# A two-layer transformer kernel on eight cores: the feed-forward network in two halves with silu by tanh, the stacked keys prepared in another order, and the experts' down projections loaded later

**Profile.** The page is one execution under the profiler, slowest core; times in us unless marked ns, Lnnn a source line. Parts: engine busy times, 40 slices in busy tenths (PEclk is TensorE's granted clock), DMA queues, the critical chain, the costliest instruction groups (busy, mean ns, idle before and its releaser), DMA issues.

```text
span 327.5 us, 5958 instructions; the slowest of 8 cores (318.4 to 327.5 us)
## 1 busy us (share of the span) xinstructions
PE 304.3 (93%) x2420; PEld 240.9 (74%) x2420; DVE 188.9 (58%) x330; ACT 181.6 (55%) x280; POOL 89.7 (27%) x111
## 2 busy tenths in 40 slices
PE   7599999999999999999998999798799999798886
PEld 3387678888999999999997977466567788574362
DVE  1678988796758768454653426787834353104261
ACT  2477679887633342433424458667758888550141
POOL 2068899887810000000000010024560300002000
PEclk9789999999999999999999999999799999789999
DMA  5968009952400300000000630033999979940000
GB/s 71 330 252 269 2 13 285 308 213 34 151 1 2 64 2 0 2 0 19 16 2 0 210 64 0 10 138 78 211 226 220 216 193 262 217 93 0 0 2 6
DMA packets 23893, 34.26 MB, mean 105 GB/s; under 512 B 7285, under 2 KB 18874, under 8 KB 22970
## 3 DMA queue, kind: packets, MB, share of 16 engines
q1 hardware_dynamic: 23866, 33.88, 39.4%
HBM read 26.50 MB, written 0.03 MB: 81 GB/s over the span
## 4 chain that ended last, share of the span: by engine, by line
PE 81%; DVE 9%; DMA 3%; ACT 3%; issue 2%; POOL 1%; SPq 1%; POOLq 0%; DVEq 0%; ACTq 0%
PE ps L1664 17%; PE ps L1939 6%; PE ps L1959 5%; PE ps L1633 5%; PE ps L1634 5%; PE ps L1635 5%; PE ps L1613 4%; PE ps L1611 4%; PE ps L1612 4%; DMA wk<-in_L_xattn_Wk 3%; PE ps L1547 2%; PE ps L1591 2%; PE ps L2103 1%; PE ps L1696 1%; PE ps L1575 1%
## 5 line engine op out<-in xcount | busy, mean ns | idle before, releaser
L824 ACT ACTIVATE p_sb<-s_sb,shift 128x1024 f32<-128x1024 f32 x32 | 36.8, 1151 | 57.2 <-DVE s_sb L1105 57.2
L1664 PEld LDWEIGHTS ps<-ctx_nat,p_sb 128*128 128x128 f32 x512 | 61.8, 191 | 4.1 <-ACT p_sb L824 1.7
L1664 PE MATMUL ps<-ctx_nat,p_sb 128*128 128x129 f32 x512 | 62.6, 275 | 1.1 <-ACT p_sb L824 1.1
L1105 DVE TENSOR_TENSOR s_sb<-ps,k_stats 128x1024 f32<-128x1024 f32 x32 | 39.2, 1224 | 36.1 <-PE ps L1613 32.4
L1116 DVE TENSOR_REDUCE k_stats<-sq 128x4 f32<-128x512 f32 x64 | 43.2, 685 | 6.3 <-ACT sq L812 5.3
L666 POOL TENSOR_TENSOR k_stats<-k_stats,neg_half 128x16 f32<-128x16 f32 x16 | 46.4, 2902 | 1.3
L812 ACT ACTIVATE sq<-ps 128x512 f32<-128x512 f32 x64 | 38.2, 599 | 9.8 <-PE ps L1635 4.7
L969 ACT ACTIVATE xb_p<-ps,xb_shift 128x1024 f32<-128x1024 f32 x32 | 34.2, 1117 | 9.4 <-PE ps L1959 4.6
L1633 PE MATMUL ps<-wk_hi,ctxT_hi 128*128 128x512 f32 x64 | 28.9, 452 | 4.7 <-DVE wk_lo L1084 4.7
L1611 PE MATMUL ps<-q_hi,ctxT_hi 128*128 128x512 f32 x64 | 27.9, 435 | 0.0
L1635 PE MATMUL ps<-wk_hi,ctxT_lo 128*128 128x512 f32 x64 | 26.0, 406 | 0.0
(11 more groups left out here) (393 smaller groups left out, 515.1 us busy)
## 6 DMA issues: line engine op xcount, KB each, us to landing
xb_kT<-xb_khi SPq DMA_DIRECT2D x16, 256.0 KB, 5.5
mo_gate<-in_L_ffn_gate_proj SPq DMA_DIRECT2D x4, 896.0 KB, 15.0
mo_up<-in_L_ffn_up_proj SPq DMA_DIRECT2D x4, 896.0 KB, 12.8
mo_down<-in_L_ffn_down_proj SPq DMA_DIRECT2D x4, 896.0 KB, 19.8
wq<-in_L_xattn_Wq SPq DMA_DIRECT2D x2, 1024.0 KB, 12.7
wo<-in_L_xattn_Wo SPq DMA_DIRECT2D x1, 2048.0 KB, 20.2
w<-in_L_ffn_w SPq DMA_DIRECT2D x2, 1024.0 KB, 10.0
xb_kT<-xb_klo SPq DMA_DIRECT2D x8, 256.0 KB, 5.8
```

Source lines behind the costliest of these rows:

```text
L1105: dve.tensor_tensor(s_sb[:, i % 2, :, :].rearrange("p c (h s) -> p c h s", h=G), ps[:, score_bank(i):score_bank(i) + 2, :].rearrange("p c ...
L1664: last = pe.matmul(at, p_sb[:, i % 2, t, h * S:(h + 1) * S], ctx_nat[:, c, 0:C + 1], start=first and h % 2 == 0, stop=(c2 == NC // 2 - 1 a ...
```

**Starting point.**

| what | us |
|---|---|
| median of the timed runs (lowest, highest) | 326.06 (325.89, 333.42) |
| the profiled execution's own time | 329.26 |
| its span on the slowest core (core 1) | 327.5 |
| spans of the eight cores, 0 to 7 | 318.4, 327.5, 318.9, 325.4, 324.9, 323.8, 320.6, 320.5 |
| mean granted clock of TensorE, cores 0 to 7, share of full speed | 0.995, 0.974, 0.995, 0.99, 0.989, 0.989, 0.985, 0.991 |

**Reference program.**

```python
# layer 0, feed forward (bitlinear158: RMS norm, rows rounded to 8 bits, ternary weights)
h = jax.nn.silu(bitlinear158(x, w1, b1))          # 256 -> 1024
h = jax.nn.gelu(h, approximate=False)
h = layer_norm(h, ln_g, ln_b)
x = x + bitlinear158(h, w2, b2)                   # 1024 -> 256
# layer 1, cross attention, 16 heads of 16, 2048 keys (the last 16 apart)
q = _ln((x @ Wq + bq).reshape(b, s1, H, HD), qn_w, qn_b)
k = _ln(k, kn_w, kn_b)
p = softmax(q @ k^T * HD ** -0.5);  ctx = p @ v
# layer 1, attention of one head, then 16 experts, the best 4 of each row
act = jax.nn.silu(x @ gate_proj) * (x @ up_proj)
out = act @ down_proj
```

**Modification.** The inner stream of 1024 is worked on in two halves of 512. ScalarE's Silu gives way to a Tanh and a product with 1 + tanh on VectorE, halved in the Gelu's scale. The clip of the rounded values is done where the transposed values leave PSUM, by VectorE, in place of ScalarE's copies. ScalarE takes over the products with the masks for the keys' reciprocals (`k_columns`). The last blocks of keys are spread and normalised behind the second product, in another order of banks. The keys' third and fourth blocks are normalised inside and behind the second quantisation. The moves of the first eight heads' keys go out four heads at a time, each with its own count on a semaphore; the load of `mo_up[3]` stands ahead of the other heads' moves, not behind them, and `mo_down` waits for 30 pairs of units' scores where it waited for 16.

```diff
                 sp.wait_ge(M["xb_k_high"], (t + 1) * TBLOCKS)
-                for j, n in ((0, 0), (2, 1), (0, 1), (2, 0), (0, 2), (2, 3), (0, 3), (2, 2)):
-                    if t == 0 and n == 2 and j == 0:
-                        sp.wait_ge(M["ff_normed"], B)
-                    quadrant(j, xb_khi[t], n)
-                sp.wait_ge(M["xb_k_low"], (t + 1) * TBLOCKS)
-                for n in (2, 0, 3, 1):
-                    quadrant(1, xb_klo[t], n)
-
-            sp.wait_ge(M["ff_h_done"], 1)
+                if t == 0:
+                    sp.wait_ge(M["ff_normed"], 2)
+                for first in (0, 2):
+                    for j, n in ((0, 0), (2, 1), (0, 1), (2, 0)):
+                        quadrant(j, xb_khi[t], first + n)
+                    sp.wait_ge(M["xb_k_low"], (t + 1) * TBLOCKS)
+                    for n in (0, 1):
+                        quadrant(1, xb_klo[t], first + n)
+                    if t == 0:
+                        loaded = M["xb_kT1_loaded"]
...
-            sp.wait_ge(M["xb_kT0_loaded"], 12 * 16)
+            sp.wait_ge(M["sb_w_psum"], 5)
+            expert_weights(mo_up, "L1_ffn_up_proj", 3)
+            sp.wait_ge(M["xb_kT0_loaded"], 6 * 16)
+            sp.wait_ge(M["xb_kT1_loaded"], 6 * 16)
             sp.wait_ge(M["xb_q_psum"], 1)
             stack_keys(1, M["xb_kT1_loaded"])
 
 
-            sp.wait_ge(M["sb_w_psum"], 5)
-            expert_weights(mo_up, "L1_ffn_up_proj", 3)
-            sp.wait_ge(M["xb_kT1_loaded"], 12 * 16)
+            sp.wait_ge(M["xb_kT1_loaded"], 18 * 16)
             sp.dma_start(mo_r[:, :], a["L1_ffn_router_w"]).then_inc(M["mo_r_loaded"], 16)
             expert_weights(mo_up, "L1_ffn_up_proj", 2)
...
-            sp.wait_ge(M["xb_s_psum"], UNITS // 4)
+            sp.wait_ge(M["xb_s_psum"], UNITS // 2 - 2)
...
-            for b in (3, 4, 5):
-                k_low(b)
+            pool.wait_ge(M["ff_qT_done"], 3)
+            k_low(2)
             ln_rstd(3)
-            pool.wait_ge(M["xn_ready"], 4 * B)
-            for b in (6, 7):
+            k_low(3)
...
+            def k_columns(t):
+
+                act.wait_ge(M["xb_k_rstd"], 2 * t + 1)
+                for g in range(TBLOCKS):
+                    act.activation(xb_rk[:, g, :], xb_dev[:, :], ACT.Copy, scale=quad_mask[:, g:g + 1]).then_inc(M["xb_rk_done"], 1)
+                act.wait_ge(M["xb_rk_done"], 5 * t + TBLOCKS)
+                if t > 0:
+                    act.wait_ge(M["xb_k_spread"], TBLOCKS)
+                act.activation(xb_rk_hi[:, :, :], xb_rk[:, :, :], ACT.Copy).then_inc(M["xb_rk_done"], 1)
...
-                act.wait_ge(M["ff_silu"], b + 1)
-                act.activation(ff_h[:, b, :], ff_h2[:, b, :], ACT.Gelu).then_inc(M["ff_gelu"], 1)
+            k_deviations(1)
+
+            act.activation(xb_den[:, 0:1], eps2[:, 0:1], ACT.Gelu)
             k_high(1)
+            halves = [slice(t * HALF, (t + 1) * HALF) for t in range(2)]
+            for t, r in enumerate(halves):
+                act.wait_ge(M["ff_h_done"], t + 1)
+                act.activation(ff_sq[:, 0, r], ff_h[:, 0, r], ACT.Tanh, scale=0.5).then_inc(M["ff_silu"], 1)
+            for t, r in enumerate(halves):
+                act.wait_ge(M["ff_h_done"], 2 + t + 1)
+                act.activation(ff_h[:, 0, r], ff_h2[:, 0, r], ACT.Gelu, scale=0.5).then_inc(M["ff_gelu"], 1)
+            for u in range(4):
+                values(u)
+            for t, r in enumerate(halves):
+                act.wait_ge(M["ff_normed"], t + 1)
+                act.activation(ff_sq[:, 0, r], ff_h2[:, 0, r], ACT.Square, accum_out=ff_ss[:, t, :]).then_inc(M["ff_ss_done"], 1)
+            k_columns(1)
             k_high(2)
-            values(2)
-            values(3)
+            for u in range(4, VBLOCKS):
+                values(u)
             k_high(3)
-            values(4)
-            values(5)
-            for b in range(B):
-                act.wait_ge(M["ff_normed"], b + 1)
-                act.activation(ff_sq[:, b, :], ff_h2[:, b, :], ACT.Square, accum_out=ff_ss[:, 1, b:b + 1]).then_inc(M["ff_ss_done"], 1)
-            k_high(4)
             single_head_copy(0)
-            values(6)
...
-            for b in (5, 6, 7):
+
+            act.activation(xb_den[:, 0:1], eps2[:, 0:1], ACT.Sqrt)
+
+
+            xnT_copy(2)
+            act.wait_ge(M["xb_k_spread"], KBLOCKS)
+            for b in range(TBLOCKS, LATE_HIGH):
...
+                for r in halves:
+                    chained(dve.tensor_scalar(dst[:, 0, r], src[:, 0, r], ff_r[:, i, :], ff_s[:, i, :], ALU.mult, ALU.mult))
+                    dve.tensor_scalar(dst[:, 0, r], dst[:, 0, r], ROUND, -ROUND, ALU.add, ALU.add).then_inc(M["ff_q_done"], 1)
...
+            def clipped(part, dst, src):
+
+                dve.wait_ge(M["ff_qT_psum"], part)
+                dve.tensor_scalar(dst, src, 127.0, -128.0, ALU.min, ALU.max).then_inc(M["ff_qT_done"], 1)
...
+            for t, r in enumerate(halves):
+                dve.wait_ge(M["ff_gelu"], t + 1)
+                chained(dve.bn_stats(ff_stats[:, 0, t, :], ff_h[:, 0, r]))
+            dve.bn_aggr(ff_mv[:, 0, :], ff_stats[:, 0, :, :]).then_inc(M["ff_lnvar"], 1)
+            dve.wait_ge(M["ff_lnvar"], 1)
+            for r in halves:
+                chained(dve.scalar_tensor_tensor(out=ff_h2[:, 0, r], in0=ff_h[:, 0, r], scalar=ff_mv[:, 0, 0:1], in1=lng_all[:, r], op0=ALU.subtract, op1=ALU.mult))
+            dve.wait_ge(M["ff_lnrstd"], 1)
+            for r in halves:
+                dve.scalar_tensor_tensor(out=ff_h2[:, 0, r], in0=ff_h2[:, 0, r], scalar=ff_rstd[:, :], in1=lnb_all[:, r], op0=ALU.mult, op1=ALU.add).then_inc(M["ff_normed"], 1)
+            dve.wait_ge(M["ff_normed"], 2)
+            quantise(1, ff_h2, ff_h, halves, lambda: k_normalise(2))
+            for g in range(2):
+                clipped(2 + g, ff_qT2[:, 4 * g:4 * g + 4, :], ps[:, 4 + g, :].rearrange("p (i s) -> p i s", s=S))
+            scale_back(1)
             k_normalise(3)
...
-            k_reciprocals(1)
-            k_normalise(4)
-            for b in range(B):
-                dve.wait_ge(M["ff_gelu"], b + 1)
-                for t in range(2):
-                    chained(dve.bn_stats(ff_stats[:, b, t, :], ff_h[:, b, t * 512:(t + 1) * 512]))
-                dve.bn_aggr(ff_mv[:, b, :], ff_stats[:, b, :, :]).then_inc(M["ff_lnvar"], 1)
-                dve.wait_ge(M["ff_lnvar"], b + 1)
-                chained(dve.scalar_tensor_tensor(out=ff_h2[:, b, :], in0=ff_h[:, b, :], scalar=ff_mv[:, b, 0:1], in1=lng_all[:, :], op0=ALU.subtract, op1=ALU.mult))
-                dve.wait_ge(M["ff_lnrstd"], 1)
-                dve.scalar_tensor_tensor(out=ff_h2[:, b, :], in0=ff_h2[:, b, :], scalar=ff_rstd[:, b:b + 1], in1=lnb_all[:, :], op0=ALU.mult, op1=ALU.add).then_inc(M["ff_normed"], 1)
-            dve.wait_ge(M["ff_normed"], B)
...
+            for u in range(2, VBLOCKS):
+                v_block(u)
+                if u == 3:
+                    single_head_transpose(0)
+            pe.wait_ge(M["ff_h_done"], 2)
+            warm_up(5, 4)
             for g in range(2):
+                pe.wait_ge(M["ff_q_done"], 2 + g)
                 for t in range(4):
                     last = pe.transpose(ps[:, 4 + g, t * P:(t + 1) * P], ff_h[:, 0, (4 * g + t) * P:(4 * g + t + 1) * P], ident[:, :])
                 last.then_inc(M["ff_qT_psum"], 1)
-            single_head_transpose(2)
...
+                if ic % 4 == 0:
+                    pe.wait_ge(M["ff_qT_done"], 2 + ic // 4)
+                last = pe.matmul(ps[:, 1, 0:D], ff_qT2[:, ic, :], w2qT[:, :, ic, :], start=(ic == 0), stop=(ic == FC - 1))
             last.then_inc(M["y_psum"], 1)
 
-            pe.wait_ge(M["xb_k_norm"], KBLOCKS)
-            single_head_product(0)
-
-
+            single_head_transpose(1)
+            single_head_transpose(2)
+            k_spread(4)
+            k_spread(5)
+            pe.wait_ge(M["xb_k_norm"], 3)
+            xn_transposes(3)
             pe.wait_ge(M["xb_q_ready"], 3)
-            pe.wait_ge(M["xb_v_done"], VBLOCKS)
...
+            k_spread(6)
+            k_spread(7)
             pe.wait_ge(M["xnT_ready"], 3)
             for kc in range(KC):
                 last = pe.matmul(ps[:, 1, 0:D], xnT[:, kc, :], xb_wq[:, kc, :], start=False, stop=(kc == KC - 1))
             last.then_inc(M["xb_q_psum"], 1)
+            pe.wait_ge(M["sb_w_done"], 3)
+            pe.wait_ge(M["xb_k_norm"], 6)
+            single_head_product(0)
             single_head_product(1)
             pe.wait_ge(M["x_updated"], 3)
...
-                    pe.wait_ge(M["xb_kT0_loaded"], 12 * 16)
+                    pe.wait_ge(M["xb_kT0_loaded"], 6 * 16)
                     pe.wait_ge(M["sb_w_done"], 4)
                     warm_up(3, 4)
+                if m == NC:
+                    pe.wait_ge(M["xb_kT1_loaded"], 6 * 16)
                 if m == UNITS // 2:
-                    pe.wait_ge(M["xb_kT1_loaded"], 12 * 16)
```

(97 more changed lines are left out.)

125 lines of the change are left out of this document (54 added, 71 removed).

**Estimate beforehand.** Bounds: feed-forward chain, q, loop's start and, from unit 32, the other eight heads' keys. Span 327.5 + 6 (later second part) + 2.5 (clock) - 5 (late down projections) = 331, less 3 for timing: 328.5 us, range 317 to 335.

**Outcome.** The edit cost 4.5% of the run time.

The changed kernel takes 340.32 us (median of 4 runs, 338.87 to 343.15), the kernel before 328.79 us on the same chip (median of 4, 325.89 to 333.42). The ratio is 1.045 with a 95% interval of [1.032, 1.058]: slower by 4.5%. The profiled execution of the changed kernel took 338.87 us, with a span of 337.2 us on the slowest core, core 4.

What follows compares the result with a forecast made beforehand.

Steps and rivals of the forecast that it cites:

- The later start of the moves: SP queue: the fourth key block, normalised behind the second clip, has its high part ready at 234.8 us instead of 225.9.
- the same moves take the same 38.4 us: SP queue's key moves: duration unchanged at 38.4 us, expert load ahead of the second eight heads, landing at 273 to 274 us.
- the loop's start: TensorE's loop: starts 3 us earlier, like the second product's end, reaches unit 32 at 264 us and stands 9 us.
- The sum: Whole kernel: 327.5 + 6 + 2.5 - 5 = 331 us of span, from the parts expected to lose or gain.
- Unit 32 was to run 6 us later than before: TensorE's loop: its second part, from unit 32, starts 6 us later, after standing 9 us for the keys.
- the clock after the idle time: Loop behind unit 32: a lower granted clock after 9 us of idle time costs about 2.5 us.
- The 3 us between the profiled execution's time (329.26) and the timed median (326.06): Step from span to time: the timed median was 3 us under the profiled run, so 331 became 328 to 329.
- The gain in the feed-forward chain: Feed-forward network: without the 1.28 us table load and with overlapping halves, the second product ends 3 us earlier, at 234 us.
- The late down projections: Loop's second part: loading them late takes back a 2.29 us stall and the slow clock behind it, together 5 us.

**Why the prediction was wrong.**

**The main cause.** The SP queue's stream of transfers, not the work of the feed-forward network, set the end. Its first key move starts 9.6 us later, as the fourth block of keys is made ready later, and a load of 896 KB was put into its midst, so the last keys land 16.3 us later (median over the cores 260.7 before, 277.0 after). Before, the keys had 3.6 us to spare; now TensorE's loop stands at unit 32 until they are there, on every core, and runs it 12.8 us later (277.1 in place of 264.3). The median span grew by 12.4 us (322.2 to 334.6), so the loss is all ahead of unit 32: behind it the kernel took 57.9 us before and 57.5 after. The forecast was 328.5 us with a range of 317 to 335; measured were 340.32 us, against 328.79 for the kernel before on the same chip.

**The later start of the moves: seen, and a little too small.** The forecast had the first move wait for the fourth block of keys, normalised behind the second clip, and begin at 234.8 us. It began at 236.3 on the slowest core, 1.5 us later. This delay alone, put into the kernel before by one wait of the SP queue, cost 1.9% (ratio 1.019 [1.012, 1.027], 6.2 us), with the feed-forward network as it was.

**The step that failed: "the same moves take the same 38.4 us".** The forecast named the 896 KB of `mo_up[3]` that now stand ahead of the second eight heads' moves and gave them no time. The sequence took 43.5 us on the slowest core, and 43.4 against 37.0 by the medians. With that load put back behind the keys it took 37.7 us, the keys landed 6.7 us sooner and the median span fell from 334.6 to 328.1 us (337.12 us timed, ratio to before 1.029 [1.017, 1.042]). So the missing term was 5 to 6 us. Issuing the load costs the queue 0.43 us; the DMA engines were 0.94 busy in this stretch, so it is most likely the load's bytes that the moves behind it wait for. The Trainium skill, "DMA: Bandwidth & Descriptors", section "Queues, rings and completion order", states that DMAs issued by SP share one row of rings whose descriptors each DMA engine takes in order, and this measurement agrees.

**A step that failed without setting the time: the loop's start.** The forecast had unit 0 run 3 us earlier and the loop reach unit 32 at 264 us, to stand there for 9. By the medians unit 0 ran 2.2 us later (247.9 in place of 245.7), though the second product ended 2.3 us sooner: the blocks of keys that were put between the two, and a granted clock of 0.66 to 0.77 on five cores from 235 to 250 us (1.00 on all before), go with a stretch from the product's end to unit 0 of 15.6 us in place of 11.1 (12.7 on the three cores that kept 1.00). Behind unit 11 TensorE then waited 0.9 to 6.5 us for the small loads of the last rows, which the SP queue issues behind the first key moves and which come late with them. So the loop reached unit 32 at some 271.5 us and stood 5.5 (1.5 to 8.7). Earlier last keys alone would have won about that much; with the 896 KB load put back unit 32 ran at 271.0 us, hardly held by the keys.

**The sum, on the slowest cores.** Unit 32 was to run 6 us later than before and ran 12.6 us later (267.2 on core 1 before, 279.8 on core 4 after). Of the missing 6.6 us, 5.1 are the moves (43.5 less 38.4) and 1.5 the start. What comes after unit 32 agrees on these two cores: 2.5 us more for the clock after the idle time, less 5 us for the down projections loaded late, makes −2.5, and 60.3 us became 57.4, −2.9. But core 1 was the one with the longest stretch behind unit 32 before; by the medians it went from 57.9 to 57.5 us only, so the agreement of the sum is in part luck, and the two terms were not measured apart. A second slip lies in going from span to time. The 3 us between the profiled execution's time (329.26) and the timed median (326.06) were taken off the span of 331, but that time is itself 1.8 us above its span of 327.5; the step done rightly gives some 329.5. The term had no ground either: after the change the timed median was 1.5 us above the profiled run (340.32 and 338.87). Without it the forecast would have been about 333 us.

**The gain in the feed-forward chain: half of it.** The table load of 1.28 us between silu and gelu is gone, as foreseen. The Trainium skill, "ScalarE activation tables: per-element evaluation and per-set limits", section "What a function is on this engine", gives 1283 ns for changing sets, and the trace's 1.28 us agree; tanh and gelu had no load between them here. But the chain from the attention block (its division by the sums) to the end of the second product became only 1.5 us shorter (28.9 to 27.4 us by the medians), where 3 were forecast. The rounded values were ready at 228.3 us on core 4 and were transposed at 232.34, behind blocks of values that waited 6.2 us for ScalarE's copies and ran there at a granted clock of 0.62 in 226 to 235 us. With the copies spread around tanh and gelu the chain was 24.1 us and the kernel took 336.73 us. A shorter chain helps here by way of the moves' start, which hangs on it: they began 2.8 us sooner and the median span fell by 3.2 us.

**The late down projections: right in kind.** Put into the kernel before alone, they made it 0.9% faster (324.32 against 326.74 us, ratio 0.991 [0.987, 0.995]), and TensorE's stalls of 2.1 to 4.1 us at the scores on four cores fell to 0.3. In the changed kernel this gain lies inside the 12.4 us of loss. The forecast of 5 us was read from the slowest core, whose stretch behind unit 32 was the longest of all (60.4 us, median 57.9).

**Left open.** In the changed kernel with three orders put back together (the fourth block of keys normalised ahead of the clip, two blocks of values copied ahead of tanh, the load of `mo_up[3]` behind the keys) the keys landed at 268.1 us, still 7.4 us later than before, and the median span was 326.4 against 322.2 us. The start is 5.5 us of that. The moves took 39.4 us in place of 37.0, as 3.5 us in place of 0.7 went by between the landing of the first eight heads' keys and the first move of the others, while the queue issued small loads or, on two cores, waited for the keys' high parts. No kernel was run with that gap closed. Its four timed runs spread from 328.4 to 357.7 us, so its time is known only roughly.

**What to carry to other kernels.**

Where a stream of moves has little time to spare (here 3.6 us), compute its landing as start plus everything that stands ahead in the same queue, in bytes and not in issue time: 896 KB set ahead cost 5.7 us, where the issue took 0.43. Ask of every reordering of an engine's program which transfer its result starts; here the fourth block of keys behind the second clip left the DMA engines of the slowest core idle for 9 us (a DMA share of 0.00 where it had been 0.91) and was paid at the end, but for the time that had been to spare. Look for every wait that hangs on the same queue: with the last keys sooner, the loop is held by the small loads of the last rows. Measure the parts of a change alone: this one held a gain of 0.9% that its other parts covered.

**What was not expected of the hardware.**

- A load of 896 KB that SP issues ahead of 12 moves of 256 KB, in a stretch where the DMA share was 0.94, made the sequence 5.7 us longer (43.4 to 37.7 us when it went behind).
- TensorE stood 2.1 to 4.1 us in "issue" at the scores, on four cores of eight, nearly all of it while 3.6 MB of down projections were loaded; with the load some 17 us later, when the loop was all but through, the same instructions had 0.3 us. What these stalls are made of the profile doesn't show.
- In one run (fourth block of keys early) the mean granted clock of six cores stayed between the two levels of 1.2 and 2.4 GHz, at 0.79 to 0.82 of full speed in the last 31 us. From unit 32 to the end they took 62.4 to 63.2 us, where the two cores at 0.96 and 0.97 took 57.7. What brings it about is open.
